# Queries and keys three head pairs ahead, and key transfers one slot earlier, in a cross-attention and mixture-of-experts kernel

### What is the reference?

```python
# layernorm, then cross-attention with 16 heads of 64 to a context of 128 x 192
q = (layernorm(x) @ Wq)              # heads split off
k, v = (ctx @ Wkv)                   # heads split off
atten = softmax(einsum('bhid,bhjd->bhij', q, k) * 64 ** -0.5)
x = x + einsum('bhij,bhjd->bhid', atten, v) @ Wproj + bproj
# layernorm, then eight experts, the best two of each token
t = layernorm(x)
top2_w, top2_idx = top_k(softmax(t @ gate_w.T), 2)
expert_out = silu(einsum('nh,edh->ned', t, expert_w) + expert_b)
x = x + sum(gathered(expert_out, top2_idx) * top2_w) @ combine_w.T
```

### What does the change do?

Queries and keys are made three head pairs ahead of the slot and not two (slot u makes u+3), in three places: TensorE, ScalarE and VectorE. The scores stay at u+1. The transfer of the keys of head pair u+2, not u+1, is issued in slot u, and `qk_s`, `k_s` and their semaphores have three buffers. The queries and keys of the next pair of sequences begin in slot 5 and not in slot 6, so TensorE waits for the split context there. Room for the third buffers comes from laying the probabilities over the staging area and the bias rows over `xn2`, with one wait of VectorE for the stored biases.

```diff
...
 
 CHUNKS = (8, 8, 7, 6, 3)
 RING = 3
+
+AHEAD = 3
 BANKS = 3
 
 
...
         block_row_i = sb("block_row_i", [P, 1], I32)
         block_row = sb("block_row", [P, 2])
         zero_rows = sb("zero_rows", [P, C])
-        bias_raw = sb("bias_raw", [E + 1, C])
-        bias_s = hilo("bias_s", [E + 1, C])
 
         x_raw = sb("x_raw", [P, 2, C])
         c_raw = sb("c_raw", [P, 2, N2])
...
         cT = [(sb(f"cT{b}_hi", [P, 2, N2], F32R), sb(f"cT{b}_lo", [P, N2], F32R)) for b in range(2)]
         v_s = hilo("v_s", [P, 2, D])
 
-        qk_s = [sb(f"qk_s{b}", [P, 2, 2, N2], F32R) for b in range(2)]
-        k_s = [sb(f"k_s{b}", [P, 2, 2, N2], F32R) for b in range(2)]
-        probs = [sb(f"probs{b}", [P, 4, P]) for b in range(2)]
+        qk_s = [sb(f"qk_s{b}", [P, 2, 2, N2], F32R) for b in range(AHEAD)]
+        k_s = [sb(f"k_s{b}", [P, 2, 2, N2], F32R) for b in range(AHEAD)]
         pT_s = hilo("pT_s", [P, 4 * P])
         o_s = [hilo(f"o_s{b}", [P, 2, P]) for b in range(2)]
         x1 = sb("x1", [P, 2, C])
         xn2 = [sb(f"xn2_{b}", [P, 2, C]) for b in range(2)]
+
+        bias_raw = xn2[1][0:E + 1, 0, :]
+        bias_s = [xn2[0][0:E + 1, h, :].bitcast(F32R) for h in range(2)]
         x1T = hilo("x1T", [P, 2, N2])
         before_f = sb("before_f", [P, P])[:, :]
 
...
         x_block = [carve(C, 1) for _ in range(RING)]
         y_block = [carve(C, 1) for _ in range(RING)]
         th = [carve(C, 1) for _ in range(2)]
+        probs = [carve(P, 4) for _ in range(2)]
         taken[0] = 6 * D
 
         o_full = carve(P, 2)
...
         table_stored = [sem(f"table_stored{r}") for r in range(RING)]
         bias_stored = sem("bias_stored")
         x1_saved = sem("x1_saved")
-        k_in = [sem(f"k_in{b}") for b in range(2)]
+        k_in = [sem(f"k_in{b}") for b in range(AHEAD)]
         scattered = [sem(f"scattered{b}") for b in range(2)]
         y_rows_done = sem("y_rows_done")
         dump_cleared, cleared, clear_ready, zero_ready = (
...
 
                 n = j * HEAD_PAIRS + p
                 sp.wait_ge(qk_lo, n + 1)
-                wait(sp, s_made, n - 1)
-                if n < 2:
+                wait(sp, s_made, n - AHEAD + 1)
+                if n < AHEAD:
                     sp.wait_ge(zeroed, 2)
                 for h in range(2):
                     rows = slice(h * HALF, (h + 1) * HALF)
-                    sp.dma_start(k_s[p % 2][rows, h, :, :].bitcast(F32),
-                                 qk_s[p % 2][rows, 1, :, :].bitcast(F32)).then_inc(k_in[p % 2], 16)
+                    sp.dma_start(k_s[n % AHEAD][rows, h, :, :].bitcast(F32),
+                                 qk_s[n % AHEAD][rows, 1, :, :].bitcast(F32)).then_inc(k_in[n % AHEAD], 16)
 
             def clear_after(c):
 
...
             load_ctx(1)
             load_x(1)
             for s, i, u in slots():
-                if exists(i) and u + 1 < SLOTS:
-                    spread_keys(i, u + 1)
-                if exists(i + 1) and u + 1 == SLOTS:
-                    spread_keys(i + 1, 0)
+                if u < 6 and exists(i):
+                    spread_keys(i, u + 2)
+                if u >= 6 and exists(i + 1):
+                    spread_keys(i + 1, u - 6)
                 if u == 3 and exists(i):
                     wait(sp, x1_done, i)
                     if i == 0:
...
             def queries_keys(j, p):
                 if p == 0:
                     pe.wait_ge(drained["turn_x"], j + 1)
+                    pe.wait_ge(ctx_lo, j + 1)
+                    pe.wait_ge(ctx_rest, j + 1)
                 if j == 0 and p == 0:
                     pe.wait_ge(w_hi, BY_VECTOR)
                     pe.wait_ge(w_lo_dve, BY_VECTOR)
...
                 ]).then_inc(qk_made, 1)
 
             def scores(j, p):
-                pe.wait_ge(k_in[p % 2], 32 * ((j * HEAD_PAIRS + p) // 2 + 1))
-                wait(pe, exp_done, j * HEAD_PAIRS + p)
+                n = j * HEAD_PAIRS + p
+                pe.wait_ge(k_in[n % AHEAD], 32 * (n // AHEAD + 1))
+                wait(pe, exp_done, n)
                 for t in range(2):
                     mm = products(s_ps[:, t * N2:(t + 1) * N2].rearrange("p (h n) -> p h n", h=2), three(
-                        (0, 1), (0, 1), lambda part: qk_s[p % 2][:, 0, part, t * P:(t + 1) * P],
-                        lambda part: k_s[p % 2][:, :, part, t * P:(t + 1) * P]))
+                        (0, 1), (0, 1), lambda part: qk_s[n % AHEAD][:, 0, part, t * P:(t + 1) * P],
+                        lambda part: k_s[n % AHEAD][:, :, part, t * P:(t + 1) * P]))
                 mm.then_inc(s_made, 1)
 
             def turn_probs(j, p):
...
                 if u > 0 and now:
                     turn_probs(i, u - 1)
                 general(s, "early")
-                if u < 6 and now:
-                    queries_keys(i, u + 2)
-                if u >= 6 and nxt:
-                    queries_keys(i + 1, u - 6)
+                if u < 5 and now:
+                    queries_keys(i, u + AHEAD)
+                if u >= 5 and nxt:
+                    queries_keys(i + 1, u - 5)
                 if u < 7 and now:
                     scores(i, u + 1)
                 if u == 7 and nxt:
...
 
             def qk(j, p):
                 n = j * HEAD_PAIRS + p
-                wait(act, s_made, n - 1)
-                split_hi(qk_made, n + 1, [(qk_s[p % 2][:, :, 0, :], qk_ps[:, :].rearrange("p (g n) -> p g n", g=2))], qk_hi)
+                wait(act, s_made, n - AHEAD + 1)
+                split_hi(qk_made, n + 1, [(qk_s[n % AHEAD][:, :, 0, :], qk_ps[:, :].rearrange("p (g n) -> p g n", g=2))], qk_hi)
 
             def pT(j, p):
                 n = j * HEAD_PAIRS + p
...
                 if s - 2 in plan.turn:
                     tanh(plan.turn[s - 2][2])
                 general(s, "early")
-                if u < 6 and now:
-                    qk(i, u + 2)
-                if u >= 6 and nxt:
-                    qk(i + 1, u - 6)
+                if u < 5 and now:
+                    qk(i, u + AHEAD)
+                if u >= 5 and nxt:
+                    qk(i + 1, u - 5)
                 if u == 7 and before:
                     gate_exps(i - 1)
                 if u == 3 and nxt:
...
                 dve.reciprocal(inv_sums[p % 2][:, :], sums[p % 2][:, :]).then_inc(inv_done, 1)
 
             def qk(j, p):
-                split_lo(qk_hi, j * HEAD_PAIRS + p + 1, [
-                    (qk_s[p % 2][:, :, 1, :], qk_ps[:, :].rearrange("p (g n) -> p g n", g=2), qk_s[p % 2][:, :, 0, :])], qk_lo)
+                n = j * HEAD_PAIRS + p
+                split_lo(qk_hi, n + 1, [
+                    (qk_s[n % AHEAD][:, :, 1, :], qk_ps[:, :].rearrange("p (g n) -> p g n", g=2), qk_s[n % AHEAD][:, :, 0, :])], qk_lo)
 
             def pT(j, p):
                 split_lo(pT_hi, j * HEAD_PAIRS + p + 1, [(pT_s[1][:, :], pT_ps[:, :], pT_s[0][:, :])], pT_lo)
...
                     expert_out(plan.turn[s - 2][2])
                 if s - 3 in plan.mix:
                     combined(plan.mix[s - 3])
-                if u < 6 and now:
-                    qk(i, u + 2)
-                if u >= 6 and nxt:
-                    qk(i + 1, u - 6)
+                if u < 5 and now:
+                    qk(i, u + AHEAD)
+                if u >= 5 and nxt:
+                    qk(i + 1, u - 5)
                 if u < 7 and now:
                     row_max(i, u + 1)
                 if u == 7 and nxt:
...
                 if u == 3 and before:
                     wait(dve, made["turn_x1"], i - 1)
                     wait(dve, scattered[(i - 1) % 2], 64 * ((i - 1) // 2))
+                    if i - 1 < 2:
+                        dve.wait_ge(bias_stored, 96)
                     normalise(i - 1, 1, x1, xn2[(i - 1) % 2], xn2_done)
                 if u == 4 and nxt:
                     rest_lo(i + 1)
...
                     in_offset=bass.IndirectOffsetOnAxis(ap=y_row_of[:, m, k:k + 1], axis=0)).then_inc(
                         gathered[m % 2], 16)
 
-            for b in range(2):
+            for b in range(AHEAD):
                 pool.memset(k_s[b][:, :, :, :].bitcast(F32), 0.0)
             for r in range(RING):
                 pool.memset(b_block[r][:, :].bitcast(F32), 0.0)
```

More of the change, by code:

```diff
@@ L385, in keep_bias @@
                 for h in range(2):
-                    of = bias_s[h][:, :].bitcast(F32)
+                    of = bias_s[h].bitcast(F32)
                     sp.dma_start(of_expert[0:E, h, :], of[0:E, :]).then_inc(bias_stored, 16)
@@ L826, in _ @@
                     act.wait_ge(ebias_in, 32)
-                    act.copy(bias_s[0][:, :], bias_raw[:, :]).then_inc(ebias_hi, 1)
+                    act.copy(bias_s[0], bias_raw).then_inc(ebias_hi, 1)
                 if i == 0:
@@ L1098, in _ @@
                     dve.wait_ge(ebias_hi, 1)
-                    dve.tensor_tensor(bias_s[1][:, :], bias_raw[:, :], bias_s[0][:, :].bitcast(F32),
```

(1 more changed line is left out.)

### Where does the old version spend its time?

How to read it: one execution, slowest core, us unless ns; L and a number is a source line. 1 busy time by engine, 2 the same in 40 slices (tenths; PEclk the granted TensorE clock), 3 DMA queues, 4 the chain that set the end, 5 groups by cost and what they waited for, 6 DMA issues and landing times.

```text
span 1835.8 us, 39451 instructions
## 1 busy us (share of the span) xinstructions
PE 1580.8 (86%) x11835; PEld 1493.6 (81%) x11835; DVE 1242.0 (68%) x3090; ACT 1062.8 (58%) x2904; POOL 912.6 (50%) x1213
## 2 busy tenths in 40 slices
PE   4679999997999999996999999979999988965664
PEld 3669899997899989996998998978998988855554
DVE  6457878776777777876777777767777776643222
ACT  4446666664666666664666666646666655642232
POOL 3435555554544444664555555645555554553132
PEclk9889999998999999998999999989999998987577
DMA  6353333333566665343676775446777634776885
GB/s 213 104 193 87 87 87 90 90 98 87 152 200 198 208 201 170 99 108 112 196 211 204 215 211 169 109 123 201 216 212 210 194 105 136 205 235 221 236 276 152
DMA packets 187211, 303.81 MB, mean 165 GB/s; under 512 B 24725, under 2 KB 119162, under 8 KB 186490
## 3 DMA queue, kind: packets, MB, share of 16 engines
q1 hardware_dynamic: 174714, 267.71, 50.0%
q0 software_dynamic: 12288, 33.57, 5.6%
HBM read 164.06 MB, written 70.01 MB: 128 GB/s over the span
## 4 chain that ended last, share of the span: by engine, by line
PE 40%; DMA 16%; DVE 11%; issue 11%; SPq 10%; ACT 7%; POOL 5%; ACTq 0%; POOLq 0%; DVEq 0%
PE gen_ps L490 14%; DMA k_s<-qk_s 13%; PE s_ps L490 7%; PE proj_ps L490 5%; PE qk_ps L490 5%; PE o_ps L490 4%; PE pT_ps L528 3%; DVE qk_s L839 2%; SPq L359 2%; ACT stage L697 2%; POOL sorted_x L1149 1%; ACT probs L724 1%; PE gen_ps L578 1%; SPq L404 1%; DVE stats L855 1%
## 5 line engine op out<-in xcount | busy, mean ns | idle before, releaser
L1139 POOL CAST o_s_hi<-stage 128x256 fp32r<-128x256 f32 x256 | 102.1, 399 | 579.0 <-ACT stage L697 577.5
L724 ACT ACTIVATE probs<-s_ps,neg_max 128x128 f32<-128x128 f32 x1024 | 293.0, 372 | 127.8 <-DVE neg_max L881 108.7
L490 PE MATMUL s_ps<-k_s,qk_s 128*128 128x256 f32 x1536 | 243.7, 296 | 104.4 <-DMA k_s<-qk_s 101.5
L490 PEld LDWEIGHTS s_ps<-k_s,qk_s 128*128 128x128 f32 x1536 | 204.4, 194 | 127.6 <-DMA k_s<-qk_s 126.8
L1130 POOL TENSOR_TENSOR probs<-probs,inv_sums 128x512 f32<-128x512 f32 x256 | 266.3, 1040 | 19.2 <-DVE inv_sums L890 19.2
L697 ACT CAST v_s_hi<-gen_ps 128x512 fp32r<-128x512 f32 x128 | 75.1, 587 | 276.1 <-PE gen_ps L490 273.6
L697 ACT CAST pT_s_hi<-pT_ps 128x512 fp32r<-128x512 f32 x256 | 150.9, 589 | 145.0 <-PE pT_ps L528 134.0
L888 DVE TENSOR_REDUCE sums<-probs 128x4 f32<-128x512 f32 x256 | 174.8, 683 | 72.6 <-ACT probs L724 68.6
L881 DVE TENSOR_REDUCE neg_max<-s_ps 128x4 f32<-128x512 f32 x256 | 174.5, 681 | 68.1 <-PE s_ps L490 67.1
L839 DVE TENSOR_TENSOR pT_s_lo<-pT_ps,pT_s_hi 128x512 fp32r<-128x512 f32 x256 | 172.2, 673 | 57.5 <-ACT pT_s_hi L697 55.9
L839 DVE TENSOR_TENSOR qk_s<-qk_ps,qk_s 128x512 fp32r<-128x512 f32 x256 | 175.5, 685 | 36.1 <-ACT qk_s L697 35.5
(11 more groups left out here) (169 smaller groups left out, 4884.9 us busy)
## 6 DMA issues: line engine op xcount, KB each, us to landing
w_block<-expert_table SPq DMA_DIRECT2D x163, 512.0 KB
k_s<-qk_s SPq DMA_DIRECT2D x512, 128.0 KB
stage<-sorted_x SPq DMA_DIRECT2D x163, 128.0 KB
sorted_y<-stage SPq DMA_DIRECT2D x163, 128.0 KB
x_raw<-in_x SPq DMA_DIRECT2D x32, 256.0 KB
c_raw<-in_ctxT SPq DMA_DIRECT2D x32, 256.0 KB
stage<-in_x SPq DMA_DIRECT2D x32, 256.0 KB
x_kept<-x SPq DMA_DIRECT2D x32, 256.0 KB
```

What stands on the lines that cost most here:

```text
L490: mm = pe.matmul(out_ap, l, r, start=start and n == 0, stop=stop and n == len(terms) - 1, skip_group_check=skip)
L724: last = act.activation(probs[p % 2][:, k, :], s_ps[:, k * P:(k + 1) * P], ACT.Exp, bias=neg_max[p % 2][:, k:k + 1])
L1139: pool.tensor_copy(hi[:, :, :], o_full).then_inc(o_hi, 1)
```

### What were the times without the change?

| | |
|---|---|
| time, median of 3 runs | 1842.36 us (1840.22 to 1845.17) |
| profiled execution, its own time | 1837.86 us |
| span of the profiled execution | 1835.8 us |
| TensorE (PE) busy | 1580.8 us, 86% |
| VectorE (DVE) busy | 1242.0 us, 68% |
| ScalarE (ACT) busy | 1062.8 us, 58% |
| GpSimd (POOL) busy | 912.6 us, 50% |
| granted TensorE clock, mean | 0.945 of full speed |

### What was predicted before the run?

The prediction took TensorE to bound the kernel from 60 to about 1650 us. Its sum, 1842.4 - 101.5 + 10 + 15, gave about 1766 us; it forecast 1768 us, range 1745 to 1812.

### Did it help?

The kernel now needs 6.3% less time.

The changed kernel took 1725.66 us (median of 4 runs, 1724.26 to 1727.23) against 1841.29 us for the kernel before (4 runs, 1836.12 to 1845.17). The ratio is 0.9374, with a 95% interval of 0.9349 to 0.9399, so it is 6.3% or 115.6 us faster. The profiled execution has a span of 1722.5 us, 113.3 us less than before.

What follows compares the result with a forecast made beforehand.

Steps and rivals of the forecast that it cites:

- TensorE bounds the kernel there: From 60 to about 1650 us TensorE is the bound: busy 555.3 of 600 us, only the idle 44.7 us winnable there.
- What stays of the wait: Score matmuls' key wait: 10 of 101.5 us stay, the excess of few longer waits, mostly from 60 to 120 us.
- What the waits behind it take back: The attended product, already waiting 18.8 us for its probabilities, gets less time, so 15 us come back there.
- The price of the wait: Score matmuls waiting for the key transfer, TensorE's largest idle item: 101.5 us in 67 waits, longest 12.4 us.
- The lead: Time from key transfer's issue to its scores: about 4.5 us, and one 7.0 us slot more makes about 11.5 us.
- Where the transfer's lateness came from: Key transfer in the slot shown: issued at 905.18, scores from 909.73, so about 4.5 us; issuing one slot earlier removes waits up to 7 us.
- The strongest way to a slower time: Slot 5 needs the next pair's context split: 3 us wait in each of 32 pairs, about 1855 us; chance of slower 0.08.

Runs made afterwards that it cites:

- the queue freed: Kernel before with only SyncE's queue changed: expert weight stores one slot later, the eight clears two by two in slots 1 to 4; 1785.76 us, ratio 0.9698.

### Why was the prediction right in kind and too small in size?

The main cause of the measured 115.6 us: the scores no longer wait for the key transfer. On the weight-load row that wait fell from 126.8 to 14.4 us, and with nearly all of it taken away in the old order (scores reading the keys of the head pair before, which makes other values, with one wait of 10.0 us left) the kernel took 1713.2 us. Two things had made the wait. The first is transfers that SyncE issued late behind other work: moving only that work brought the kernel before to 1785.8 us, 54 us less. The second is mainly the travel of keys issued at once. In that kernel the weight loads still waited 87.6 us for keys, 58 us of it for such transfers. The changed kernel with the same work of SyncE moved and each key transfer held back to its old lead took 1784.1 us, so the 60 us from 1785.8 to 1725.7 us came with the longer lead. Where expert work runs, the travel took 3.7 us against a lead of 4.5 us (medians; the lead already holds the waits): 105 of 184 score groups there began right at the landing of their keys, and 3 after the change.

The prediction was 1768 us, with a range of 1745 to 1812, and the time came out 42 us below the forecast. (The terms of its sum give 1766 us; the other 2 us have no source in it.)

- **That TensorE bounds the kernel there and the key wait is what goes.** Right. The gain lies wholly between the first and the last scores, and the end keeps its 231.4 us. But the idle time of TensorE was not all that could be won there, as the prediction held: from the tenth pair of sequences to the last scores 25.8 of the 83.2 us came from the matmul row's busy time (1076.0 to 1050.2 us).
- **What stays of the wait, put at 10 us.** Right: 13.3 us on the row that the prediction read, 14.4 us on the weight loads.
- **What the waits behind it take back, put at 15 us.** Right in size, by luck. All idle time of the weight loads fell by 342.2 - 249.0 = 93.2 us (span less busy time, 1835.8 - 1493.6 before and 1722.5 - 1473.5 after), the key wait by 112.4 us, so other idle time grew by 19.2 us. The prediction gave all of it to the attended product, which took back 5.4 us on this row (26.0 to 31.4 us). The larger part is the wait before the matmuls of queries and keys, 1.0 us before and 20.3 us after. 9.7 us of it are one wait ahead of the first scores, where other waits shrank, and 7.2 us in 15 waits are for the context of the next pair of sequences.
- **The price of the wait, 101.5 us.** This is the first step that failed. The number came from the matmul row, which calls the drain of the matmuls ahead busy. The weight-load row has 126.8 us: in one slot looked at, the same wait was 2.01 us there and 1.81 us on the matmul row, and 0.2 us for each of 113 waits is an estimate of 23 us, near the 25.3 us between the rows.
- **The sum put right**: 112.4 us less key wait, 19.2 us more of other idle time, 20.1 us less busy time, 112.4 - 19.2 + 20.1 = 113.3 us, which is the difference of the two spans. Busy and idle time make up the span on any row, so that the sum closes proves nothing about its terms: on the matmul row it is 88.2 - 8.7 + 33.8 us. What the weight-load row adds is how much of the 113.3 us was waiting.
- **The lead, from 4.5 to 11.5 us.** The 4.5 us matches the median of 4.5 us before. After it is 9.7 us: it grew by 5.2 us and not by 7. The 7.0 us were one slot, and the slots of this stage lasted 6.4 us in the mean before and 5.9 us after; the 4.5 us also held waits that are now gone. That cost little, as only 3 of 184 score groups are still late in the pairs with expert work.
- **Where the transfer's lateness came from.** The prediction took it for travel time alone. A gain of 54 us, nearly half as much as that of the change, was to be had from the stuck queue alone.
- **The strongest way to a slower time**, a wait of 3 us per pair for the context now needed in slot 5. It did not come: the queries waited 7.2 us for the context in all on the weight-load row (4.0 us on the matmul row), 15 times, 0.5 us at most. The 1855 us given for it do not follow from its terms either: 32 waits of 3 us are 96 us, which gives 1862 us with the forecast key gain and 1938 us without it.

On the clock, the Trainium skill (page "TensorE: Matmul & The Clock Gate", section "HAM oscillation — how this bites in real kernels") says that waits for transfers between bursts of matmuls let the engine fall back to its slower clock. By that rule fewer waits also make the matmuls faster, and the traces agree: 85.3 us at 1.2 GHz between the first and the last scores before, 30.7 us after.

What stays open is why the kernel whose scores read the older keys is still 8 to 12 us faster than the changed one. By the spans of the two profiles, 11.4 us apart, 3.9 us of it lie in the seven pairs with attention alone, 4.9 us in the pairs with expert work, and 3.0 us in the end, while the first two pairs took 1.0 us longer. The 7.2 us that the changed kernel waits for the context (3.3 and 3.9 us in the first two of these) and the other kernel does not are of that size, but no run separates them. The key wait hardly differs, 14.4 against 10.0 us.

### What carries over to other kernels?

Price a wait of TensorE on its weight-load row, not on its matmul row, and look at the granted clock in the same stretch: the wait costs more than its own length where the clock falls behind it. When a transfer is late, first compare its issue with the moment its data were ready. Where the queue issued it late, moving the other work of that queue helps by itself (54 us here); where it was issued at once, what helped here was a longer lead, from an earlier producer (60 us more). A third buffer without an earlier producer bought nothing here.

### What did the runs show of the hardware that was not expected?

Small transfers issued right behind a very large one came late. The kernel before clears 4,992 KB with one transfer, and the keys behind it are held up at the issue as well (transfers of 92 to 112 us with their median us to landing, then SyncE's timeline there):

```profile
sorted_x<-zero_rows SPq DMA_DIRECT2D x1, 4992.0 KB, 18.0
```

```profile
94.25 0.60 SPq L461 DMA_DIRECT2D sorted_x<-zero_rows  x1
98.01 12.94 SPq L359 DMA_DIRECT2D k_s<-qk_s  x4
```

The first of these issues lasted 9.2 us by itself. The longest key wait of each run lies right there: 12.6 us on the weight loads before, 9.6 us in the changed kernel, 16.1 us with the queue freed, 10.0 us where the scores read the keys of the head pair before. One slot more of lead does not cover 18 us. Whether the queue or the shared DMA engines hold the keys up there, no run separates.

Keys moved alone took 2.4 us from their second issue to landing (median, pairs with attention only), and 3.0 us beside the expert work. The Trainium skill (page "DMA: Bandwidth & Descriptors", section "Anatomy of one DMA — SWDGE (gpsimd) path") gives a fixed part of about 2 us for each transfer, fitted there for transfers issued by GpSimd; these 2.4 us from SyncE's queue are of that size.
